# Shared-tile work around the second attention and router, the order of stores and index tables, and a shorter search chain

### What is the reference?

```python
def xattn(h, adj_raw, Wq, Wk, gamma_raw):        # h: ctx (4, 512, 128); adj_raw: layernorm(x)
    sim = einsum('bhnd,bhmd->bnm', Q, K) / (sqrt(d) * H)
    threshold = top_k(sim, 153)[0][:, :, -1:]    # the 153rd largest of 512, for each row
    A = sigmoid(sim) * (sim >= threshold)
    A = (A + swapaxes(A, -1, -2)) * 0.5
    return (1 - gamma) * adj_raw + gamma * A     # gamma = sigmoid(gamma_raw)

x = x + xattn(ctx, layernorm(x), Wq, Wk, gamma_raw)
z = layernorm(x)                                 # 2048 tokens of 512
scores = sigmoid(z @ gate_w)                     # 16 experts
selected = top_k(scores + expert_bias, 2)[1]     # the two weights are normalised to sum 1
shared = silu(z @ shared_gate_w) * (z @ shared_up_w) @ shared_down_w
routed = sum over e of comb[:, e] * (silu(g_e) * u_e @ experts_down[e])
x = x + shared + routed
```

### Which lines change?

Nothing of what is computed is left out. The search interpolates by another formula, with less steps in series, and without the clip of its fraction; the copy of the trial values for ACT goes away. On the queue, z of the second half is stored before experts 1 and 2 are loaded, and x of the second half before expert 4. The up product and the gate of shared tile 6 move ahead of the second attention on PE, ACT and GpSimd; the rest of tiles 6 and 7 stays between attention and router on PE. On GpSimd the gate multiply of tile 7 now stands before z, and the add of tile 5 behind z and the first two low parts. ACT scales five sigmoids of the second half ahead of the attention into free PSUM banks (four before). The router's logits for tiles 4 to 7 of a half are computed with z as the stationary operand, so that they need no copy and no transpose. The splits of expert 0 move to an earlier place on ACT and DVE. The token indices are computed ahead of the loop tables, and the first gather is issued before the other indices are copied.

```diff
...
         ps_y = [stack.enter_context(nc.psum_tensor(f"ps_y{i}", [P, 512], f32)) for i in range(2)]
         ps_m = stack.enter_context(nc.psum_tensor("ps_m", [P, 512], f32))
-        sgg = [*ps_gu, *ps_y]
+        sgg = [2 * [*ps_gu, *ps_y], [*ps_s, *2 * [ps_m, ps_gu[1], ps_y[1]]]]
+
+        ps_bad = [ps_s[0], ps_y[0]]
         z_dram = nc.dram_tensor("z_dram", [B * N, H], f32, kind="Internal").ap()
...
             load_expert(0)
             store_z(0)
+            store_z(1)
             sp.wait_ge(x1_rd, T)
             sp.wait_ge(ex_ld, 32)
             load_expert(1)
             sp.wait_ge(ex_ld, 64)
             load_expert(2)
-            store_z(1)
             sp.dma_start(out[B * N:, :], x_sb[:, 0, :]).then_inc(o_st, 16)
...
             sp.wait_ge(y_mm, T)
             sp.wait_ge(ex_ld, 96)
             load_expert(3)
+            store_out(1)
             sp.wait_ge(inv_mm, 2)
             sp.wait_ge(ex_ld, 128)
             load_expert(4)
-            store_out(1)
             sp.wait_ge(tab_rd, 4)
             with sp.Fori(RING, E) as e:
...
             gate(0, 0)
             gate(1, 1)
             shared(2, ATTENTION_AT)
+            gate(HALF - 2, 0)
             attention(1)
-            gate(HALF - 2, 0)
             add_shared(HALF - 4, 0)
+            gate(HALF - 1, 1)
             layernorm(1)
-            gate(HALF - 1, 1)
-            add_shared(HALF - 3, 1)
-
             z_low(HALF, 0)
             z_low(HALF + 1, 1)
+            add_shared(HALF - 3, 1)
             shared(HALF, T - 2)
             gate(T - 2, 0)
             for s in range(4):
                 g.wait_ge(z_st[s], 16 * T // 4)
             g.wait_ge(tok_rd, 1)
-            for t in range(GATHERS):
+            gather_index(0, 0)
+            gather(0, 0)
+            gate(T - 1, 1)
+            for t in range(1, GATHERS):
                 gather_index(t, t)
-            gather(0, 0)
             gather(1, 1)
-            gate(T - 1, 1)
+            add_shared(T - 4, 0)
+            add_shared(T - 3, 1)
             gather(2, 2)
             gather(3, 3)
-            for i in range(T - 4, T):
-                add_shared(i, i % 2)
+            add_shared(T - 2, 0)
+            add_shared(T - 1, 1)
             g.wait_ge(row_rd, 1)
...
                 a.wait_ge(gam_rd, 1)
                 for j in range(first, last):
                     a.wait_ge(sig_rd, h * HALF + j + 1)
-                    if j >= len(sgg):
-                        a.wait_ge(a_rd, h * HALF + j + 1 - len(sgg))
-                    act(sgg[j % len(sgg)][:], sig[:, j, :], ACT.Copy, scale=gam[:, 1:2]).then_inc(sgg_rd, 1)
+                    if j >= 4 + h:
+                        a.wait_ge(a_rd, h * HALF + j - 3 + h)
+                    act(sgg[h][j][:], sig[:, j, :], ACT.Copy, scale=gam[:, 1:2]).then_inc(sgg_rd, 1)
             def squares_of_x1(h):
...
                     a.wait_ge(zt_tr, h * HALF + j + 1)
                     act(xnT[:, j, :], ps_s[j % 2][:], ACT.Copy).then_inc(zt_ev, 1)
                     if j == TB:
-                        copy_logits(h, 0)
-                copy_logits(h, 1)
-                a.wait_ge(lg_mm, h + 1)
+                        copy_logits(h)
+                    if h and j == HALF - 2:
+                        act(table[:], gamma[:], ACT.Sigmoid)
+                a.wait_ge(lt_mm, (h + 1) * HALF)
                 act(scores[:, h * HALF:(h + 1) * HALF, :].rearrange("p t e -> p (t e)"), ps_m[:, 0:HALF * E], ACT.Sigmoid).then_inc(sc_rd, 1)
             def gate(i, s):
...
                 for i in range(first, last):
                     if 1 <= i < PASSES - 2:
                         signs(1, i + 2)
-                    if i == ATTENTION_AT:
-                        a.wait_ge(upc_rd, ATTENTION_AT)
-                        a.wait_ge(y_ev, ATTENTION_AT - 2)
-                        scaled_sigmoids(1, 0, HALF)
-                        squares_of_x1(1)
-
-                        act(w_sh_high[:], w_sh[:, 0, 0:KC * 2 * F], ACT.Copy).then_inc(shw_high, 1)
                     gate(i, i % 2)
                     if HALF <= i < T - 2:
                         z_high_part(i + 2, i % 2)
...
                 sigmoids(0, 2 * (q - 1), 2 * q)
             a.wait_ge(ct_ev, B)
             a.wait_ge(g_ev, B)
-            scaled_sigmoids(0, 0, len(sgg))
+            scaled_sigmoids(0, 0, 4)
             row_squares(0, 0, HALF)
             negated_means(1)
             row_squares(1, 0, HALF)
-            scaled_sigmoids(0, len(sgg), HALF)
+            scaled_sigmoids(0, 4, HALF)
             sigmoids(1, 0, HALF)
             squares_of_x1(0)
             layernorm(0)
             signs(1, 2)
-            shared(0, HALF)
+            shared(0, ATTENTION_AT - 1)
+            split_high(0)
+            shared(ATTENTION_AT - 1, ATTENTION_AT)
+            a.wait_ge(upc_rd, ATTENTION_AT)
+            a.wait_ge(y_ev, ATTENTION_AT - 2)
+            a.wait_ge(zt_ev, HALF)
+            a.wait_ge(sc_rd, 1)
+            scaled_sigmoids(1, 0, 5)
+            gate(ATTENTION_AT, 0)
+            down(ATTENTION_AT - 1, 1)
+            scaled_sigmoids(1, 5, HALF)
+            squares_of_x1(1)
+            ycopy(ATTENTION_AT - 2, 0)
+            act(w_sh_high[:], w_sh[:, 0, 0:KC * 2 * F], ACT.Copy).then_inc(shw_high, 1)
+            gate(ATTENTION_AT + 1, 1)
+            down(ATTENTION_AT, 0)
+            ycopy(ATTENTION_AT - 1, 1)
             layernorm(1)
             shared(HALF, HALF + 2)
-            split_high(0)
-            shared(HALF + 2, HALF + 4)
             split_high(1)
-            shared(HALF + 4, T)
+            shared(HALF + 2, T)
             down(T - 1, 1)
+            copy_x(0, 0)
             ycopy(T - 2, 0)
             ycopy(T - 1, 1)
-            copy_x(0, 0)
             a.wait_ge(gu_mm, T)
             split_high(2)
...
                         mm(ps_s[i % 2][:], gT[:, b, j * P:(j + 1) * P], ctxT[:, b, :], start=True, stop=True).then_inc(s_mm, 1)
             pe.wait_ge(s_ev, T)
+            def count_bad(h):
+                if h:
+                    pe.wait_ge(y_ev, ATTENTION_AT - 3)
+                pe.wait_ge(bad_rd, h + 1)
+                mm(ps_bad[h][0:1, 0:1], badp[:], ones_e[:, 0:1], start=True, stop=True).then_inc(bad_mm, 1)
+
             def attention(h):
                 o = h * HALF
-
-                pe.wait_ge(bad_rd, h + 1)
-                mm(ps_s[0][0:1, 0:1], badp[:], ones_e[:, 0:1], start=True, stop=True).then_inc(bad_mm, 1)
                 for j in range(HALF):
                     b0 = o + j // TB * TB
                     pe.wait_ge(a_rd, b0 + TB)
...
                     pe.wait_ge(zt_ev, o + j + 1)
                     if j == TB:
-                        pe.wait_ge(lt_ev, 2 * h + 1)
+                        pe.wait_ge(lt_ev, h + 1)
+                        for i in range(TB):
+                            tr(ps_m[:, i * E:(i + 1) * E], lgT[:, i, :], ident[0:E, 0:E])
                     if h and j == 0:
                         pe.wait_ge(sc_rd, 1)
                     for k in range(KC):
-                        last = mm(ps_m[0:E, j % TB * P:(j % TB + 1) * P], gate_w[:, k, :], xnT[:, j, k * P:(k + 1) * P],
-                                  start=(k == 0), stop=(k == KC - 1))
+                        ks = slice(k * P, (k + 1) * P)
+                        if j < TB:
+                            last = mm(ps_m[0:E, j * P:(j + 1) * P], gate_w[:, k, :], xnT[:, j, ks], start=(k == 0), stop=(k == KC - 1))
+                        else:
+                            last = mm(ps_m[:, j * E:(j + 1) * E], xnT[:, j, ks], gate_w[:, k, :], start=(k == 0), stop=(k == KC - 1))
                     last.then_inc(lt_mm, 1)
                 for j in range(HALF):
                     pe.wait_ge(z_rd, o + j + 1)
...
                     if j >= 1:
                         logits(j - 1)
                 logits(HALF - 1)
-
-                pe.wait_ge(lt_ev, 2 * h + 2)
-                for j in range(HALF):
-                    last = tr(ps_m[:, j * E:(j + 1) * E], lgT[:, j, :], ident[0:E, 0:E])
-                last.then_inc(lg_mm, 1)
             def product(bank, high, low, w, w_of, n):
...
             def shared():
                 for i in range(T):
                     if i == ATTENTION_AT:
+                        count_bad(1)
+                        shared_up(i)
+                        shared_ht(i - 1)
                         attention(1)
-                    if i == HALF:
+                        shared_down(i - 2)
+                        shared_up(i + 1)
+                        shared_ht(i)
+                        shared_down(i - 1)
                         router(1)
+                    if ATTENTION_AT <= i < HALF:
+                        continue
                     if i == PREFIX_AT:
                         prefix()
                     if i == INVERT_AT:
...
                         d.wait_ge(acc_rd, counted)
```

(140 more changed lines are left out.)

### Where does the old version spend its time?

One profiled execution on the slowest core, in us unless ns is written; L12 is line 12 of the kernel. 1 busy time (PEld: TensorE's weight loads), 2 busy tenths in 40 slices (PEclk: granted clock), 3 DMA queues, 4 the chain that ended last, 5 costly groups with the idle time before them and its releaser, 6 DMA issues.

```text
span 489.5 us, 8007 instructions
## 1 busy us (share of the span) xinstructions
PE 354.7 (72%) x1592; PEld 252.2 (52%) x1593; DVE 304.4 (62%) x772; ACT 241.9 (49%) x469; POOL 229.5 (47%) x267
## 2 busy tenths in 40 slices
PE   3950004589944989995778999999999696998700
PEld 3310003364413466665267888778777475877500
DVE  0998997898998606999684232345765555375100
ACT  2786787455534554750243343554936435745300
POOL 2040007461327554781862553567766556463441
PEclk9995555699995999997799999999999898999955
DMA  7920000210000570400378766577788869765651
GB/s 233 382 85 0 0 0 1 109 65 1 0 0 0 181 271 1 172 0 2 86 237 301 160 140 174 129 178 165 212 212 218 236 196 251 232 158 69 81 67 21
DMA packets 31159, 61.52 MB, mean 126 GB/s; under 512 B 3040, under 2 KB 4320, under 8 KB 31136
## 3 DMA queue, kind: packets, MB, share of 16 engines
q1 hardware_dynamic: 22400, 40.81, 24.5%
q0 software_dynamic: 8736, 20.45, 21.8%
HBM read 42.38 MB, written 18.87 MB: 125 GB/s over the span
## 4 chain that ended last, share of the span: by engine, by line
DVE 30%; PE 30%; DMA 18%; issue 9%; ACT 6%; POOL 2%; SPq 1%; DVEq 1%; POOLq 0%; ACTq 0%
DMA out<-y,s_idx 12%; DVE ctx_sb L1105 5%; DMA w_raw<-in_L_ffn_experts_down 5%; PE ps_gu L886 4%; PE ps_gu L888 4%; PE ps_gu L887 4%; PE ps_s L835 3%; DVE ctx_sb L1191 2%; PE ps_y L886 2%; DVE gT L1182 2%; DVE m L1187 2%; PE ps_y L888 2%; PE ps_y L887 2%; PE ps_s L930 2%; DVE w_low L1297 1%
## 5 line engine op out<-in xcount | busy, mean ns | idle before, releaser
L496 POOL DMA_INDIRECT out<-y,s_idx x39 | 64.6, 1655 | 80.8 <-DMA out<-y,s_idx 69.5
L886 PE MATMUL ps_gu<-w_high,xh 128*128 x156 | 66.4, 426 | 5.0 <-DVE xl L1396 4.0
L1396 DVE TENSOR_TENSOR xl<-ps_s,xh 128x512 fp32r<-128x512 f32 x39 | 26.9, 689 | 66.8 <-ACT xh L711 66.7
L888 PE MATMUL ps_gu<-w_high,xl 128*128 x156 | 62.5, 401 | 0.0
L887 PE MATMUL ps_gu<-w_low,xh 128*128 x156 | 62.4, 400 | 0.0
L1297 DVE TENSOR_TENSOR w_low<-w_raw,w_high (+1 forms) x64 | 57.1, 953 | 7.8 <-issue 7.7
L475 POOL DMA_INDIRECT xg<-z_dram,g_idx x39 | 45.4, 1164 | 20.2 <-issue 13.9
L686 ACT ACTIVATE w_high<-w_raw (+1 forms) x16 | 44.3, 2772 | 19.3 <-DMA w_raw<-in_L_ffn_experts_down 13.0
L435 POOL TENSOR_TENSOR x_sb<-x_sb,sim x16 | 19.8, 1267 | 50.9 <-DVE sim L1227 50.9
L757 ACT ACTIVATE sg<-ps_gu 128x256 f32<-128x256 f32 x39 | 15.1, 387 | 57.7 <-PE ps_gu L888 57.5
L771 ACT ACTIVATE y<-ps_y,w_slot 128x512 f32<-128x512 f32 x39 | 26.6, 682 | 30.4 <-PE ps_y L888 24.9
(11 more groups left out here) (246 smaller groups left out, 841.5 us busy)
## 6 DMA issues: line engine op xcount, KB each, us to landing
w_raw<-in_L_ffn_experts_gate_up SPq DMA_DIRECT2D x16, 1024.0 KB
w_raw<-in_L_ffn_experts_down SPq DMA_DIRECT2D x16, 512.0 KB
x_sb<-in_x SPq DMA_DIRECT2D x4, 1024.0 KB, 9.2
z_dram<-z_sb SPq DMA_DIRECT2D x16, 256.0 KB, 2.0
out<-x_sb SPq DMA_DIRECT2D x2, 2048.0 KB, 10.8
xg<-z_dram,g_idx POOLq DMA_INDIRECT x39
out<-y,s_idx POOLq DMA_INDIRECT x39
w_sh<-in_L_ffn_shared_gate_w SPq DMA_DIRECT2D x1, 512.0 KB, 12.9
```

Source lines behind the costliest of these rows:

```text
L496: g.indirect_dma_start(out=out, out_offset=bass.IndirectOffsetOnAxis(ap=s_idx[:, s:s + 1], axis=0), in_=y2[:, s, :], in_offset=None, compu ...
L886: mm(bank, high[:, ks], w_of(w[0], k), start=(k == 0), stop=False)
L888: last = mm(bank, low[:, ks], w_of(w[0], k), start=False, stop=(k == n - 1))
L1396: v.tensor_tensor(xl[:, s, :], ps_s[s][:], xh[:, s, :].bitcast(f32), ALU.subtract).then_inc(e_xl, 1)
```

### How long did it take before?

| what | value |
|---|---|
| measured time, median of 3 runs | 496.19 us (495.61 to 501.1) |
| time of the profiled execution, and its span | 491.19 us, 489.5 us |
| busy: PE, DVE, ACT, POOL | 354.7, 304.4, 241.9, 229.5 us |
| stretch 0 to 246 us (attention, routers, shared expert, tables): PE, DVE busy | 133.0, 187.9 us |
| stretch 246 to 489.5 us (the 39 expert tiles): PE, DVE busy | 199.0, 110.4 us |
| second search and threshold (DVE) end | 147.7 us |
| DVE writes the factor that the second half's z waits for | 164.31 us |
| chain of waits: DVE, PE, DMA, no releaser shown | 30, 30, 18, 9% of the span |

### What did the forecast say?

Up to 246 us one chain (DVE's search, attention, router, sorting, first gather) was taken to set the time, its savings passing whole through the expert tiles. 5.5 + 8 + 4.3 = 18 us, so 496 becomes 478 us, range 472 to 486.

### Did it help?

Faster: a run takes 3.4% less time than it did.

The changed kernel took 482.61 us (median of 10 runs, 474.49 to 489.92) against 494.64 us before (median of 10, 490.29 to 501.1). The ratio is 0.9657, with a 95% interval of 0.9604 to 0.971; it is lower than the quotient of the two medians, 0.976, because it leaves out every run over 1.5% above the fastest of its kernel, and of the changed kernel's ten that keeps four, 474.49 to 479.55 us. In a later set on one chip the same kernel took 488.36 us (median of 6) against 495.15 us, ratio 0.9843 (0.9788 to 0.9899). So the change gains 7 to 12 us by the medians, 17 us by those four, and how much differs from set to set. No execution under 482 us of the changed kernel was profiled, so all that follows on it rests on slower ones.

The account below looks back on a forecast made before the run.

Parts of the forecast that it names:

- the expert tiles pass on what is saved ahead of them: The 39 expert tiles after the first gather: order and work kept, so every microsecond saved earlier reaches the end.
- a little given back: Expert tiles' weight loads and scatters: might lose a little, with expert 1 loaded later and x stored before expert 4; unsized.
- The search, 5.5 us: DVE's two searches, three passes each: eight dependent levels become three, halving 1.7 us; with copies removed, about 5.5 us.
- The second router, 8 us: Second half's router: z stored first, first z earlier, steps removed ahead of scores; together 8 us off DVE's 187.07.
- the first z, forecast 1.4 us earlier: Second router on GpSimd: first z moves forward only about 1.4 us, as tile 7's gate multiply still precedes it.
- the 2.5 us forecast for the removed copy, transposes and table load: Ahead of the second router's scores: last copy, eight transposes and a ScalarE table load go away, about 2.5 us.
- The order of the queue, behind the wait for a store: Second router: storing z before two experts' loads removes GpSimd's idle 3.75 us and more before the fifth z tile.
- The sorting steps, 0 us forecast: DVE's sorting steps, between router and first gather: named in the chain, but given no gain.
- The first gather, 4.3 us: Before the expert tiles: indices ahead of tables, multiply behind one gather; last gate multiply at about 233.2, not 237.46: 4.3 us.
- the 18 us: Whole kernel: summed gain of search 5.5, second router 8 and first gather 4.3, taking 496 to 478 us.

### Why was the prediction right in direction and wrong in its sum?

The main cause of the gain is that the chain ahead of the expert tiles got shorter in two places: the search's dependent steps (DVE's second mask starts 6.15 us earlier) and the first gather (from the end of sorting to the first expert tile 5.65 us less). With the old search alone put back, the mask came 5.8 us and the first expert tile 6.1 us later. A third part of the change, the second router, was forecast as its largest gain and lost 4.1 us.

- **That the expert tiles pass on what is saved ahead of them** was right in the profiled pair only. From the second expert tile's low part to the end the two executions took 236.6 and 237.0 us, but the changed kernel's other trace took 244.5, and five traces of variants of it 237.7 to 239.9. The prediction allowed for a little given back; why it was up to 8 us is open. The first tile gave back 2.4 us in the pair: DVE's three multiplications for the slot weights, beside GpSimd's adds, took 5.09 us instead of 2.77, and PE waited for them.
- **The search, 5.5 us:** near, 6.15 measured, but partly by luck. The steps between two counts fell from 1.7 to 1.0 us, not to half, and the six gaps of both searches together from 10.8 to 6.5, which is 4.2 us. The first search brought its mask forward by 1.4 us, the second by another 4.75; where the rest comes from was not taken apart.
- **The second router, 8 us:** wrong, and the step that failed was to take only what stood on z's path before and not what the change put beside it. The split of expert 0's weights, 3.56 us of DVE subtractions with two inputs, was moved from behind the tables to the place where GpSimd makes z; the prediction does not name that move and so put it at nothing. But GpSimd's second z tile stood for the whole of DVE's two runs: 6.63 us instead of 0.77. With that split alone held until z was done, the long z tile fell to 3.14 us, the way from mask to scores from 42.3 to 35.7 us, and the kernel from 488.36 to 480.6 us in a set with both. What was left of the gain was then 2.6 us (38.2 before), not 8.
- **The terms of those 8 us,** read with the split held: the first z, forecast 1.4 us earlier, came 0.6 earlier, counted from the mask. From the first z to the end of the last it took 10.7 us instead of 13.0, and GpSimd still waited 2.25 us for a store of z (4.9 before), so the wait did not go. From the end of the last z to the scores it took 6.8 us against 6.5: the 2.5 us forecast for the removed copy, transposes and table load, for which no row was given, did not show.
- **The order of the queue, behind the wait for a store:** worth nothing in the changed kernel, where the z tile is held up for longer. With the old order put back alone, the way from mask to scores stayed at 42.33 us against 42.34.
- **The sorting steps, 0 us forecast:** 3.3 us gained in the profiled pair and 2.1 in a second execution. DVE's two-input products there took 2.9 us before and 0.8 after (`prod` with the scores). Single steps of this chain differ between traces, and not all for the better (the first cast to `wk_part` took 0.18 us before and 1.20 after); whether GpSimd's work beside them does that, and which part of the change moved it, was not tried.
- **The first gather, 4.3 us:** right in kind, 5.65 measured. From the end of the index product to the last gate multiply, the way that the forecast was worked out on, it took 5.0 us instead of 8.0, a gain of 3.0; another 2.1 us came between that multiply and the first expert tile, and 0.6 ahead of the product's end. PE's granted clock from 225 to 246 us was 1.00 instead of 0.71, which no run took apart. With the tables put ahead of the indices again, the first expert tile came 4.6 us later after the end of sorting.
- **The time:** 478 us was forecast from 496, and 482.61 and 488.36 us were measured in two sets. The first lies in my range of 472 to 486, the second above it. The direction was right. In the profiled pair the 18 us were 8.2, because 8 us of router gain were a loss of 4.1; everything else that was off adds up to 2.5 us on the other side (sorting +3.3, gather +1.4, search +0.6, first tile -2.4, the rest of the tiles -0.4). The first set's fastest executions came near the forecast (474.49 to 479.55 us); whether z was held up in them is not known.

On the z tile that was held up, the Trainium skill, page "SBUF — State Buffer", section "SBUF: two separate sides", says that the port pair which VectorE and GpSimd share is an exclusive lock: a VectorE operation with two SBUF inputs and a GpSimd operation that reads SBUF exclude each other, and the loser blocks fully. On that the trace agrees: DVE's subtractions have two inputs in SBUF, and the z tile's extra time (5.9 us) is the length of the two runs (6.0 us) to within 0.1. The block lasted over eight subtractions in a row. As recorded, the z tile started 0.09 us ahead of DVE's first subtraction (161.63 and 161.72 us), and it was still the one that waited.

### What carries over to other kernels?

For work with two inputs in SBUF, an idle slot of VectorE is free only if GpSimd is not on the critical path in it; before work is moved there, look at what GpSimd does in the same microseconds, and count two-input VectorE work as time taken from both. Read a move twice: once for the path that it leaves, once for the neighbours that it gets. And when GpSimd's instruction is several times its median, lay VectorE's timeline beside it before blaming a queue.

### What did the runs show of the hardware that was not expected?

- A GpSimd instruction of 0.77 us took 6.6 us while DVE ran eight two-input fp32 subtractions back to back (6627, 6617, 6617 and 6611 ns in four traces), and 3.14 us over four of them (two traces). In one execution, of a kernel that differs only in steps that come later, it got between them: each run of four DVE instructions was 0.41 us longer, and the longest z tile 2.77 us. So the same code has two outcomes there, about 5 us apart at the scores (180.3 and 185.0 to 185.7 us with the new search).
- It works the other way too. The same four subtractions of 128x768 took 3.56 us while GpSimd's z tile stood still and 6.76 us beside GpSimd's two-input work (two traces).
- PE's granted clock over 160 to 187 us averaged 1.00 before and 0.75 in the changed kernel. It was 0.50 from 168 to 172 us, right after the 5.88 us in which PE waited for the held z tile, and 0.50 again from 183 to 187 us, while PE was busy. With the split held the average was 0.87.
